# First prologue reordered: turned rows copied once ahead of the gates, masked queries later, gate weights stationary, padded keys copied on the chip

**Trace summary.** How to read it: one execution, slowest core, us unless ns; L and a number is a source line. 1 busy time by engine, 2 the same in 40 slices (tenths; PEclk the granted TensorE clock), 3 DMA queues, 4 the chain that set the end, 5 groups by cost and what they waited for, 6 DMA issues and landing times. The chain is left out here.

```text
span 308.7 us, 5545 instructions; the slowest of 8 cores (304.0 to 308.7 us)
## 1 busy us (share of the span) xinstructions
PE 229.9 (74%) x1968; PEld 172.1 (56%) x1968; DVE 222.8 (72%) x542; ACT 166.4 (54%) x335; POOL 111.8 (36%) x152
## 2 busy tenths in 40 slices
PE   0098996739999999600476625789999669999996
PEld 0098996427777677400222102528799537888875
DVE  5289977886697978888379996874571664877782
ACT  1107886014565787662499737744554126856740
POOL 9784005040074865470766410056920000012211
PEclk9999999978999999965579975895899776999999
DMA  2898973120000000000539824300000000700001
GB/s 66 237 244 137 144 237 109 38 68 3 2 0 2 2 0 4 0 0 0 86 92 346 150 38 64 55 2 2 2 2 2 4 1 0 276 2 0 1 0 34
DMA packets 36119, 18.94 MB, mean 61 GB/s; under 512 B 24532, under 2 KB 32572, under 8 KB 35788
## 3 DMA queue, kind: packets, MB, share of 16 engines
q1 hardware_dynamic: 35804, 18.60, 25.8%
q10 hardware_dynamic: 288, 0.00, 0.0%
HBM read 17.73 MB, written 0.87 MB: 60 GB/s over the span
## 5 line engine op out<-in xcount | busy, mean ns | idle before, releaser
L602 PE MATMUL banks<-q_masked,k_pad 128*128 128x256 f32 x128 | 39.0, 433 | 0.0
L1557 POOL TENSOR_TENSOR KT<-KT,stage_xt 128x512 f32<-128x512 f32 x6 | 7.8, 1293 | 69.7 <-DVE stage_xt L1586 69.7
L706 ACT ACTIVATE decay<-banks 128x512 f32<-128x512 f32 x32 | 19.0, 597 | 25.1 <-PE banks L609 24.8
L422 DVE TENSOR_TENSOR c_t<-banks,decay 128x512 f32<-128x512 f32 x32 | 21.9, 689 | 9.5 <-ACT decay L706 8.0
L254 POOL TENSOR_TENSOR values<-C,value_mean 64x1024 f32<-64x1024 f32 x8 | 15.5, 1937 | 31.7 <-DVE value_mean L327 31.1
L1635 ACT ACTIVATE W_raw<-banks,b_cols 128x512 f32<-128x512 f32 x32 | 21.1, 684 | 10.5 <-PE banks L1657 9.5
L602 PEld LDWEIGHTS banks<-q_masked,k_pad 128*128 128x128 f32 x128 | 24.1, 207 | 4.0 <-issue 0.3
L619 PEld LDWEIGHTS banks<-values,c_t 128*64 128x64 f32 x512 | 17.9, 140 | 13.9 <-DVE c_t L422 9.6
L573 PE MATMUL banks<-gate_w,C 128*128 128x16 f32 x64 | 14.3, 372 | 15.0 <-DMA C<-in_ctx_t_dram 15.0
L84 DVE BATCH_NORM_STATS2 row_stats<-X 128x6 f32<-128x128 f32 x72 | 15.3, 278 | 10.1 <-DMA X<-in_x_dram 7.3
L573 PEld LDWEIGHTS banks<-gate_w,C 128*128 128x128 f32 x64 | 14.2, 332 | 15.0 <-issue 15.0
(11 more groups left out here) (336 smaller groups left out, 624.2 us busy)
## 6 DMA issues: line engine op xcount, KB each, us to landing
X<-in_x_dram SPq DMA_DIRECT2D x4, 512.0 KB, 10.7
C<-in_ctx_t_dram SPq DMA_DIRECT2D x4, 512.0 KB, 11.2
k_pad<-in_ctx_t_dram SPq DMA_DIRECT2D x4, 512.0 KB, 10.7
C<-in_ctx_v_dram SPq DMA_DIRECT2D x4, 512.0 KB, 7.1
W_raw<-in_W_dram SPq DMA_DIRECT2D x1, 2048.0 KB, 11.6
C<-weight_dram SPq DMA_DIRECT2D x2, 1024.0 KB, 5.7
pos_right<-pos_dram SPq DMA_DIRECT2D x12, 64.0 KB
CT<-in_ctx_t_dram SPq DMA_DIRECT2D x1, 256.0 KB, 3.6
```

Source lines behind the costliest of these rows:

```text
L422: dve.tensor_tensor(m.c_t[z][:, :], banks[n % SCORE_BANKS], m.decay[n % len(m.decay)][:, :], ALU.mult).then_inc(sm.weighed, 1)
L602: ins = pe.matmul(banks[n % SCORE_BANKS].rearrange("p (k c s) -> p k c s", k=MASKS, c=2)[:, :, c, :], m.k_pad[:, 2 * n + c].rearrange("p r ...
L706: act.activation(m.decay[n % len(m.decay)][:, :], banks[4 + n % 2], ACT.Exp).then_inc(sm.exped, 1)
```

**Timings so far.**

| what | value |
|---|---|
| median of the timed runs | 309.76 us |
| the profiled execution's own time | 310.66 us |
| its span on the slowest core | 308.7 us (cores 304.0 to 308.7) |
| PE, DVE, ACT, POOL busy over the span | 229.9, 222.8, 166.4, 111.8 us |
| first statistics of x on VectorE | 13.66 us, after waiting 7.27 us for the transfer |
| context gate products, 64 of 16 columns | 14.3 us on TensorE |
| one of VectorE's dependent 128 x 8 operations | 0.17 us |
| GpSimd's copies into the right decay operand | from 19.17 us, 1.05 us each |
| gate rows written to DRAM (issue) | 60.46 us |

**Reference program.**

```python
gi = jnp.concatenate([q, k, v], axis=-1)          # q = layernorm(x), k = v = context
ig = (gi @ igate_w.T + igate_b).transpose(0, 2, 1)  # 8 heads
fg = (gi @ fgate_w.T + fgate_b).transpose(0, 2, 1)
...
log_f = jax.nn.log_sigmoid(fg)
cs = jnp.cumsum(log_f, axis=-1)
...
log_D = log_fg_mat + ig[..., None, :]
max_log_D = jnp.max(log_D, axis=-1, keepdims=True)
D = jnp.exp(log_D - max_log_D)
qk = jnp.einsum('bhsd,bhtd->bhst', qh, kh) / jnp.sqrt(jnp.float32(dh))
C = qk * D
normalizer = jnp.maximum(jnp.abs(C.sum(-1, keepdims=True)), jnp.exp(-max_log_D))
h = jnp.einsum('bhst,bhtd->bhsd', C / (normalizer + EPS), vh)
```

**Patch.**

- ScalarE copies a turned group out of the bank once, into the last fourth of q_masked. All four masked copies are then made on ScalarE from there: two per group during the prologue, the other 16 in places of the gate chain where ScalarE waited.
- The gate weights (padded to 32 columns) are the stationary operand; 512 turned rows or context columns stream past them into a strip of 32 partitions. Each half of the strips gets its bias on the way out, is turned back by TensorE, and VectorE copies it into the gates.
- The padded keys are written from the turned context in SBUF instead of DRAM, a quarter at a time, with the quarters of the values between them. Quarter 1 of x is issued from ScalarE's queue, ahead of the tanh scales.
- The left decay operand is spread by GpSimd instead of ScalarE. Row statistics lose three operations (the factor and the epsilon go into the logarithm's scale and bias), in the prologue and in three later places (the last quarter of the loop, the second attention, the router).
- Four filler products run on TensorE after the first scores.

The same replacements of row_variance and refine_root in the router are left out of the diff, as is the list of semaphores.

```diff
@@ -21,6 +21,7 @@
...
 ROUTE_WARM = 8
+LOOP_WARM = 4
@@ -117,6 +118,26 @@
...
+def spread_of_rows(dve, step, m, tiles):
+    stats, mean, var, tmp = m.row_stats[:, tiles, :], m.row_mean[:, tiles], m.row_tmp[:, tiles], m.row_tmp2[:, tiles]
+    dve.tensor_tensor(var, stats[:, :, 2], stats[:, :, 5], ALU.add).then_inc(step.sem, 1)
+    step.n += 1
+    step.link(dve.tensor_tensor(tmp, stats[:, :, 1], stats[:, :, 4], ALU.subtract))
+    dve.scalar_tensor_tensor(mean, tmp, 0.5, stats[:, :, 4], ALU.mult, ALU.add).then_inc(step.sem, 1)
+    step.n += 1
+    step.link(dve.tensor_tensor(tmp, tmp, tmp, ALU.mult))
+    step.link(dve.scalar_tensor_tensor(var, var, 4.0 / E, tmp, ALU.mult, ALU.add))
+def refine_root_of_rows(dve, step, var, root, tmp):
+    step.link(dve.tensor_tensor(tmp, root, root, ALU.mult))
+    step.link(dve.scalar_tensor_tensor(tmp, var, 4.0 * LN_EPS, tmp, ALU.add, ALU.mult))
+    step.link(dve.tensor_scalar(tmp, tmp, -0.125, 1.5, ALU.mult, ALU.add))
+    step.link(dve.tensor_tensor(root, root, tmp, ALU.mult))
 def l0_attention(nc, m):
@@ -130,11 +151,15 @@
...
     MASKS, SCORE_BANKS, AHEAD = 4, 3, 2
-    ACT_MASKS = 3
     G_ROW, MAX_ROW, K = S, S + 3 * NH0, S + 3 * NH0 + 24
+    banks = m.ps
     context = m.C[:, :, :].rearrange("p i f -> p (i f)")
+    def rows_turned(g):
+        return m.q_masked[:, MASKS - 1, 512 * g:512 * (g + 1)]
+    gates = banks[3].rearrange("p (n k) -> p n k", n=TILES)
     ig, fg = m.gates[:, :, 0:NH0], m.gates[:, :, NH0:2 * NH0]
-    banks = m.ps
+    strip_banks = (banks[2], banks[6])
     exp_neg_max = banks[SCORE_BANKS][:, 0:TILES * NH0]
@@ -146,21 +171,34 @@
...
             x_tiles = m.x.rearrange("(i c) s f -> (c s) i f", c=2)
-            sp.dma_start(m.gate_w[:, :, :], m.gate_wt).then_inc(m.gates_loaded, 16)
+            sp.dma_start(m.X[:, quarter(0), :], x_tiles[:, quarter(0), :]).then_inc(sm.x_in[0], 16)
+            sp.wait_ge(sm.gates_clear, 2)
+            sp.dma_start(m.gate_w[:, :, 0:2 * NH0], m.gate_wt).then_inc(m.gates_loaded, 16)
             for k in range(QUARTERS):
-                sp.dma_start(m.X[:, quarter(k), :], x_tiles[:, quarter(k), :]).then_inc(sm.x_in[k], 16)
+                if k in (1, 2):
+                    sp.dma_start(m.X[:, quarter(k + 1), :], x_tiles[:, quarter(k + 1), :]).then_inc(sm.x_in[k + 1], 16)
                 sp.dma_start(context[:, P * QT * k:P * QT * (k + 1)], m.ctx_t[:, P * QT * k:P * QT * (k + 1)]).then_inc(sm.ct_in[k], 16)
-            sp.dma_start(m.gate_bias[:, :], m.gate_b.partition_broadcast(P)).then_inc(sm.bias_in, 16)
+            for strip in range(4):
+                sp.dma_start(m.gate_bias[32 * strip:32 * strip + 2 * NH0, :], m.gate_b.unsqueeze(1)).then_inc(sm.bias_in, 16)
             sp.dma_start(m.out_w_rows[:, :], m.out_w.partition_broadcast(P)).then_inc(sm.out_w_in, 16)
-            for r in range(2):
-                src = m.ctx_t[S * r:S * (r + 1), :].rearrange("p (b t) -> p b t", t=S)
-                for half in range(2):
-                    batches = slice(B // 2 * half, B // 2 * (half + 1))
-                    sp.dma_start(m.k_pad[S * r:S * (r + 1), batches, r, :], src[:, batches, :]).then_inc(sm.keys_in, 16)
-            sp.wait_ge(sm.context_done, 1 + QUARTERS)
-            for k in range(QUARTERS):
+            def keys(k):
+                sp.wait_ge(sm.ct_in[k], 16)
+                batches = slice(B // QUARTERS * k, B // QUARTERS * (k + 1))
+                for r in range(2):
+                    src = context[S * r:S * (r + 1), :].rearrange("p (b t) -> p b t", t=S)
+                    sp.dma_start(m.k_pad[S * r:S * (r + 1), batches, r, :], src[:, batches, :]).then_inc(sm.keys_in[k], 16)
+            def values(k):
+                sp.wait_ge(sm.context_done, GROUPS // QUARTERS * (k + 1))
+                sp.wait_ge(sm.keys_in[k], 32)
                 sp.dma_start(m.C[:, quarter(k), :], m.ctx_v[:, quarter(k), :]).then_inc(sm.c_in[k], 16)
+            keys(0)
+            for k in range(1, QUARTERS):
+                keys(k)
+                values(k - 1)
+            values(QUARTERS - 1)
             sp.wait_ge(sm.sums, 1)
@@ -221,14 +259,14 @@
...
                                              pattern=[[-1, MASKS], [-MASKS, 2], [0, S]], channel_multiplier=1))
-            pool.sem_inc(sm.built, 1)
             step.link(pool.affine_select(out=m.cumsum_mat[:, :], in_=m.ones[:, :], compare_op=ALU.is_ge, fill=0.0,
...
             pool.sem_inc(sm.sums, 1)
+            for j in range(QUARTERS):
+                pool.tensor_copy(m.decay_l[0:K, quarter(j), :], m.build[0:K, 0, P * j:P * (j + 1)].unsqueeze(1).to_broadcast([K, QT, P])).then_inc(sm.operands, 1)
             for k in range(MASKS):
@@ -301,24 +339,18 @@
...
                 step.link(ins)
-                row_variance(dve, step, m, quarter(k))
+                spread_of_rows(dve, step, m, quarter(k))
                 dve.sem_inc(sm.variance, 1)
...
                 rows = quarter(k % QUARTERS)
-                refine_root(dve, step, m.row_tmp[:, rows], m.row_rstd[:, rows], m.row_tmp2[:, rows])
+                refine_root_of_rows(dve, step, m.row_tmp[:, rows], m.row_rstd[:, rows], m.row_tmp2[:, rows])
...
                     normalize(dve, m, m.stage_x[g % 2][:, j, :], g * GROUP + j).then_inc(sm.normed, 1)
-            def queries(g):
-                dve.wait_ge(sm.xt_out, g + 1)
-                for k in range(ACT_MASKS, MASKS):
-                    ins = dve.tensor_scalar(m.q_masked[:, k, 512 * g:512 * (g + 1)], m.stage_xt[g % 2], m.q_mask[:, k:k + 1], None, ALU.mult)
-                ins.then_inc(sm.q_rest, 1)
@@ -327,42 +359,37 @@
...
+            dve.memset(m.gate_w[:, :, :], 0.0).then_inc(sm.gates_clear, 1)
+            dve.memset(m.gate_bias[:, :], 0.0).then_inc(sm.gates_clear, 1)
+            dve.memset(m.row_eps[:, :], LN_EPS).then_inc(sm.eps_set, 1)
             step.link(dve.memset(m.values[:, :, :, :], 0.0))
...
+            statistics(0)
             dve.wait_ge(m.gates_loaded, 16)
             dve.tensor_tensor(m.gate_w[:, 1, :], m.gate_w[:, 1, :], m.gate_w[:, 2, :], ALU.add).then_inc(sm.gate_w, 1)
-            statistics(0)
-            root(0)
-            norm(0)
-            norm(1)
             statistics(1)
-            queries(0)
-            root(1)
-            norm(2)
-            statistics(2)
-            queries(1)
-            norm(3)
-            statistics(3)
-            queries(2)
-            root(2)
-            for g in range(4, GROUPS):
-                norm(g)
-                queries(g - 1)
-                if g == 5:
-                    root(3)
+            for k in range(QUARTERS):
+                root(k)
+                if k == 1:
+                    norm(2)
+                if 0 < k < QUARTERS - 1:
+                    statistics(k + 1)
+                if k != 1:
+                    norm(2 * k)
+                norm(2 * k + 1)
             dve.wait_ge(m.tanh_ready, 1)
...
             value_mean(0)
-            queries(GROUPS - 1)
-            dve.wait_ge(sm.bias_in, 16)
+            dve.wait_ge(sm.bias_in, 64)
             dve.wait_ge(sm.gates_done, GROUPS)
-            dve.tensor_tensor(m.gates[:, :, :], banks[2].rearrange("p (n k) -> p n k", n=TILES),
-                              m.gate_bias[:, :].unsqueeze(1).to_broadcast([P, TILES, 2 * NH0]), ALU.add).then_inc(sm.gates_out, 1)
+            dve.tensor_scalar(m.gate_strips[:, 1, :], strip_banks[1], m.gate_bias[:, 0:1], None, ALU.add).then_inc(sm.strips_out[1], 1)
+            dve.wait_ge(sm.gates_turned, 2)
+            dve.tensor_copy(fg, gates[:, :, NH0:2 * NH0]).then_inc(sm.gates_out, 1)
+            step.link(dve.tensor_copy(ig, gates[:, :, 0:NH0]))
             dve.wait_ge(sm.gates_out, 1)
@@ -534,7 +561,7 @@
...
             dve.wait_ge(sm.row_stats, 2 * QUARTERS - 1)
-            row_variance(dve, step, m, quarter(last))
+            spread_of_rows(dve, step, m, quarter(last))
             dve.sem_inc(sm.variance, 1)
@@ -551,38 +578,43 @@
...
                 pe.wait_ge(sm.normed, GROUP * (g + 1))
-                reach(pe, sm.q_out, g - 1)
+                reach(pe, sm.xt_out, g - 1)
                 for j in range(GROUP):
...
-            def gate_columns(n):
-                return banks[2][:, 2 * NH0 * n:2 * NH0 * (n + 1)]
-            def gates(g):
+            def strip(g):
+                return strip_banks[g // 4][32 * (g % 4):32 * (g % 4 + 1), :]
+            def gates_of_rows(g):
                 pe.wait_ge(sm.xt_out, g + 1)
+                pe.matmul(strip(g), m.gate_w[:, 0, :], rows_turned(g), start=False, stop=True).then_inc(sm.gates_done, 1)
+            def gates_of_keys(g):
+                pe.wait_ge(sm.ct_in[g // 2], 16)
+                pe.matmul(strip(g), m.gate_w[:, 1, :], context[:, cols(g, 512)], start=True, stop=False).then_inc(sm.context_done, 1)
+            def turn_gates(a):
+                pe.wait_ge(sm.strips_out[a], 1)
                 for j in range(GROUP):
```

(111 more changed lines are left out.)

**Forecast.** VectorE was taken to become the prologue's bound, with the loop and everything after following in one chain. Earlier gates 7.6, clock 2.4 and shorter statistics 1.2 summed to 11.2 us gained, so 298.5 us, range 293 to 304.

**Outcome.** Run time went down by 0.72%.

| | kernel before | kernel after |
|---|---|---|
| median of the runs | 310.11 us (308.82 to 311.81, 20 runs) | 307.93 us (306.84 to 310.72, 20 runs) |
| ratio, 95% interval | | 0.9928 (0.9913 to 0.9942) |
| profiled execution, its own time | 310.66 us | 310.72 us |
| span on the slowest core | 308.7 us | 309.0 us (cores 300.4 to 309.0) |

The change gains 0.7%, 2.2 us, where 11.2 us were forecast. The profiled execution is the slowest of the 20 of the kernel after: in its experts the granted clock was 0.81 for 7.6 to 15.1 us on every core, which no other profile of this study shows, so its end is not used for the gain of the change.

What follows compares the result with a forecast made beforehand.

Steps and rivals of the forecast that it cites:

- the first term: First layer's prologue: gates at 43.8 us instead of 51.4 us, so the loop starts earlier; 7.6 us gained.
- The last normalization at 38 us: Prologue: adding statistics, roots and normalizations on VectorE, the last group is normalized near 38 us.
- 5.5 us from there to the gates: Prologue's end: turning, copy, gate product, bias, turning back and copy add about 5.5 us after the last normalization.
- 16 gate products in 13.9 us instead of 28.1: TensorE in the prologue: 16 products of 512 columns, each twice the 433 ns of one with 256, take 13.9 us.
- First normalization at 16.5 us: Prologue's start: turned quarters arrive earlier but the tanh load queues behind one; first normalization at about 16.5 us, before 18.75.
- The fillers' 2.4 us: Second term, 60 to 70 us: four filler products keep the granted clock up and return about 2.4 us.
- 1.2 us from shorter statistics later: Third term: three dependent operations of 0.17 us fewer in three later serial places, about 1.2 us with gaps.
- Slower through late transfers: Before the loop: late key copies, values and weight loads delay the gate rows' round trip; 313 us, slower at 0.05.

**Why the prediction was wrong.**

The main cause: in the new prologue VectorE is what bounds the groups, and GpSimd holds it. Eight GpSimd copies stand beside its normalizations and small operations, four of them moved there from ScalarE by the change; the 32 normalizations took 12.7 us instead of 10.2 (medians of the cores), and VectorE was idle for only 1.8 of the 23.5 us from the first to the last of them. The gates came at 48.1 us, where they had come at 48.3: the groups ran 3.6 us faster than before, but the first normalization came 1.75 us later and the way from the last one to the gates took 1.7 us more.

With GpSimd's copies put after the last normalization, and its first value subtraction after the split of the gate rows, the same kernel took 301.5 us, 0.9785 of the kernel before (0.9721 to 0.9849), with the gates at 42.75 us, the 32 normalizations at 9.45 us, and VectorE's small operations among them at 3.3 us instead of 5.7. Four copies put back on ScalarE, the other four left, brought the last normalization from 40.4 to 37.4 us, but the gates only to 47.4, since ScalarE's passes then held the turned rows (TensorE waited 1.02 us for ScalarE at two groups).

The Trainium skill has the mechanism in "SBUF — State Buffer", section "Who interferes with whom": VectorE shares a pair of ports with GpSimd as an exclusive lock, taken by its two-port modes (tensor_scalar among them) and contended by its operations with two SBUF inputs while GpSimd reads. The traces agree: normalizations (1.06 us) and 128 x 8 operations (0.95 to 1.00 us) beside a copy stretched to about its length of 1.03 us; of four scans, 0.84 us alone and 4.08 us beside GpSimd's value subtractions of 1.93 us, two stretched to 1.84 and 1.95 us; the statistics, which have one input, took 1.63 us for eight beside the copies (core 4) and 1.64 us elsewhere.

Point by point:

- **The base of the first term was one core's accident.** The prediction counted its 7.6 us of earlier gates from gates at 51.4 us, read from the slowest core of one execution, to 43.8 us. There VectorE waited 7.27 us for its first rows; the other seven cores had the gates at 47.7 to 48.9 us (median of all eight 48.3). Of the 7.6 us forecast, 3.1 were never there. A second profile with the same prologue (the kernel before with four filler products) had its latest gates at 48.9 us.
- **The last normalization at 38 us.** It came at 40.4. This is the step that the main cause broke: the prediction named GpSimd's work until 28 us, but charged it only to the first two groups, as 5.40 us for eight. In fact the second root's small operations (0.95 us each instead of 0.17) and the third group (3.41 instead of 1.11 us) paid as well. With GpSimd's copies put behind it the last normalization ended at 35.4 us. These 2.4 us and the next point's 2.2 us, with the 3.1 us of the base, are what the 7.6 us went into (the prediction's 38 and 5.5 us make 43.5, of which it made 43.8).
- **5.5 us from there to the gates.** It took 7.75 us, where the old way had taken 6.05. The new end has three steps in series where there was one of 0.69 us: 0.75 us for the bias, 1.2 us until the strips are turned back, 0.42 us for the copy. Together they are 2.37 us, 1.7 more than before.
- **16 gate products in 13.9 us instead of 28.1.** They took 19.3 us. The prediction read 433 ns as a product of 256 columns, but that is one record, and the trace has two for each product (four score products stand as x8). The same holds for the products of 16 columns in the rows before: 64 records are 32 products, for the turned rows and for the context each. A product of 512 columns took 1.92 us at the lower clock level and 1.05 us at the higher. The miss cost little: on six of the eight cores no group waited over 0.4 us for TensorE, on two the last group waited 1.8 and 1.95 us.
- **First normalization at 16.5 us.** It came at 17.2 us, and at 15.45 before the change. The tanh loads stood behind a quarter of x, and the statistics of quarter 1 ahead of the first root. With the loads first again it came at 18.8 us, since quarter 1 then landed later.
- **The fillers' 2.4 us.** The mechanism was right, and the size was 2.0 us: the loop took 76.95 us instead of 79.41, and without the four products 78.98. Put alone into the kernel before they shortened it to 77.66 us and the time to 0.9961. That 2.4 came so near is in part luck: it was half of the 4.8 us at half clock in the window from 60 to 70 us, but the loop began at 66.55 us, and the clock was low until 72.1. On the slowest core of the kernel after the clock fell again at 67.5 us, and its loop took 78.2 us.
- **1.2 us from shorter statistics later.** From the last statistic to the first normalization the three places took 3.12, 2.45 and 2.45 us before, and 2.77, 2.20 and 2.20 after: 0.85 us in all, of which 0.35 lie in the loop. The other two do not show in the sum: from the maximum after the loop to the experts' first second-stage product the median core took 116.9 us before and 117.4 after. Where that 0.5 us went is open.
- **Slower through late transfers.** It did not happen: the loop started 15.6 us after the gates, as before (15.7).

The sum as measured: 0.2 us at the loop's start and 2.5 us in the loop, 2.7 us in the median of the cores, less the 0.5 us between maximum and experts, beside 2.2 us in the timed medians. The fillers are about half of it (0.9961 alone); the rest of the change gives 0.9969 without them. What in the rest gives that 0.3% is only partly settled: its loop was 0.4 us shorter, with the 0.35 us of one statistics chain in it, and its start 0.3 us earlier.

**What to carry to other kernels.**

Before work is moved to an idle GpSimd, look at what VectorE does at that time: an operation of 0.17 us can become one of 0.95 us, and moving GpSimd's work out of the way can be worth more than what the move saved (here a ratio of 0.9785 instead of 0.9928, 1.4% or 4.4 us more than the change gained). Moved work lands on something else: the copies put late pushed GpSimd's value subtraction onto VectorE's scans, and 3 us were lost again, until that was held as well. Take the start of a sum from the median of all cores, not from the slowest core of a single execution.

**What the runs showed that was not expected.**

The clock column of the kernel before reads 1.00 until 60 us on its slowest core, yet TensorE's work took as long there as it does after the change in stretches granted 0.50. The first pair is of the kernel before, the second of the kernel after (four transposes at 28 us, between first and second clock change, and the scores in a stretch at 0.50):

```profile
46.29 1.09 PE L556 MATMUL banks<-ident,num 128*128 128x128 f32 x4
...
58.23 3.62 PE L602 MATMUL banks<-q_masked,k_pad 128*128 128x256 f32 x8
```

```profile
27.88 0.66 PE L583 MATMUL banks<-ident,num 128*128 128x128 f32 x4 [1.88 <-DVE num L90]
...
55.61 3.62 PE L636 MATMUL banks<-q_masked,k_pad 128*128 128x256 f32 x8
```

By these lengths the old prologue ran at the lower level, 1.2 GHz, throughout, and the column shows 1.00 only because no change had been recorded yet (the first stands at 61.9 us). With the change the clock was up for parts of the prologue (0.66 instead of 1.09 us for four transposes), where VectorE, and not TensorE, was what most groups waited for. That the products of 512 columns brought it up was not tested by itself.

In the experts of the profiled execution of the kernel after, the granted clock was a third level on all eight cores. A window of core 2:

```profile
270.00:280.00 10.00, 10.00 (x39) 8.32 (x39) 6.92 (x13) 5.32 (x9) 1.47 (x2) 0.81 0.00 0
```

It lasted 15.1 us on the four cores of one die and 7.6 to 8.8 us on the other's. From the experts' first second-stage product to the end it took 46.6 us in the median of the cores, where each of the other seven profiles has 45.2. The Trainium skill, "TensorE: Matmul & The Clock Gate", section "Seeing it yourself", has such a level of 13/16 for a whole die as a limit on peak current under dense products; the row agrees in size. The Trainium skill, in the same section, has it hold while the load lasts; here it ended after 15.1 us at most with TensorE busy all the time, and the other seven profiles, with the same products, do not have it.
